# A two-layer transformer kernel: feed-forward quarters due in four other quads, expert tiles as a stream of their own

### Which function is being tuned?

```python
xn = _layernorm(x)
x = x + causal_attention_16_heads(xn) + top1_of_8_experts(xn)          # layer 0
xn = _layernorm(x)
v = log_map(project(xn))                                               # layer 1: attention with a metric
g = eta + 0.1 * tanh(tanh((xn - mu) @ W1.T + b1) @ W2.T + b2)
a = softmax((v @ Wq.T * abs(g)) @ (v @ Wk.T).T / 4) @ (v @ Wv.T)       # by head, no mask
f = butterfly(gelu(butterfly(xn @ W_exp + b_exp) + up_bias)) @ W_con   # 256 -> 1024 -> 256
x = x + project(project(mu) + 0.1 * a @ Wo.T) + f + b_con + down_bias
```

### What does the change do?

Before, the quarters 0 and 1 of an L1 block are due in the third and fourth quad of the L0 block ahead of it, and 2 and 3 in the first and second quad of its own. After, quarter 0 is due in the fourth quad of the L0 block, 1, 2 and 3 in the first, third and fourth quad of the L1 block, and its second quad has none. The first block of the closing pair keeps its places; the last block has 0 in the quad ahead of it, and 1, 2 and 3 in its first, third and fourth. Expert tiles keep their quads but move from the bulk stream to the stream tiles, those of an L1 block's third quad starting a quarter of a quad later, and those of an L0 block's second quad being spread over the whole quad instead of half. The metric is due over 0.4 to 1.2 instead of 0.4 to 1.0.

```diff
--- before.py
+++ after.py
@@ -505,21 +505,26 @@
         if q == 1 and more:
             links = norm_b(nb) + (router_stages(nb) if layer_of(nb) == 0 else []) + four("values", nb)
         chain += spread(links, n + 0.05, n + 0.95)
-        parts = []
-        if q in (2, 3) and more:
-            parts = ffn_stages(nb, q - 2) if layer_of(nb) == 1 else expert_stages(nb, 4 * (q - 2), 4 * (q - 1)) if bi else []
-        if q == 0:
-            parts = ffn_stages(bi, 2) + (ffn_stages(bi, 3) if pair else []) if layer_of(bi) == 1 else expert_stages(bi, 8, 12) if bi > 1 else []
-        if q == 1 and not pair:
-            parts = ffn_stages(bi, 3) if layer_of(bi) == 1 else expert_stages(bi, 12, NTILE) if bi > 1 else []
+        if more and layer_of(nb) == 1:
+            if q == 1:
+                metric += spread(metric_stages(nb), n + 0.4, n + 1.2)
+            if nb == NBL - 2 and q >= 2:
+                bulk += spread(ffn_stages(nb, q - 2), n + 0.2 * (3 - q), n + 1)
+            elif q == 3:
+                bulk += spread(ffn_stages(nb, 0), n, n + 1)
+        if layer_of(bi) == 1:
+            if pair:
+                bulk += spread(ffn_stages(bi, 2) + ffn_stages(bi, 3), n, n + 1) if q == 0 else []
+            elif q != 1:
+                bulk += spread(ffn_stages(bi, max(q, 1)), n, n + (0.9 if q == 3 else 1))
         if bi <= 1:
             tiles += spread(expert_stages(bi, 4 * q, min(4 * q + 4, NTILE)), n, n + 1)
+        elif layer_of(bi) == 0 and q <= 1:
+            tiles += spread(expert_stages(bi, 8 + 4 * q, min(12 + 4 * q, NTILE)), n, n + 1)
+        elif more and layer_of(nb) == 0 and q >= 2:
+            tiles += spread(expert_stages(nb, 4 * (q - 2), 4 * (q - 1)), n + (0.25 if q == 2 else 0), n + 1)
         if q == 2 and layer_of(bi) == 0 and bi > 1 or q == 3 and bi <= 1:
             tiles += spread(combine_stages(bi), n + 0.3, n + 1)
-        turn = q == 1 and more and layer_of(nb) == 1
-        bulk += spread(parts, n, n + (0.5 if turn else 1.0))
-        if turn:
-            metric += spread(metric_stages(nb), n + 0.4, n + 1.0)
     last = (NP_ - 1, 1, TT - 1)
     second += spread([("product", last), ("heads", last[:2])], NP_, NP_ + 0.1)
     chain += spread(finish_stages(NBL - 1), NP_, NP_ + 1)
```

### What did one profiled run look like?

How to read it: one execution, slowest core, us unless ns; L and a number is a source line. 1 busy time by engine, 2 the same in 40 slices (tenths; PEclk the granted TensorE clock), 3 DMA queues, 4 the chain that set the end, 5 groups by cost and what they waited for, 6 DMA issues and landing times.

```text
span 4502.6 us, 60574 instructions
## 1 busy us (share of the span) xinstructions
PE 4063.8 (90%) x21688; PEld 1886.1 (42%) x21688; DVE 3112.3 (69%) x6463; ACT 2327.8 (52%) x4381; POOL 961.6 (21%) x1075
## 2 busy tenths in 40 slices
PE   3666889999899989999999999999899999999997
PEld 2223345434444345443454344443354434444442
DVE  5998747766577765776676765777657765776773
ACT  0213445555455654556445654556545564465665
POOL 5457311111211122110221112110221112211100
PEclk9758899999999999999999999999999999999999
DMA  5434424234221333223222342213432232221210
GB/s 157 88 88 117 81 62 70 39 74 95 43 29 36 76 83 51 40 44 71 68 39 47 61 86 52 29 42 70 83 51 39 45 71 68 39 48 15 32 22 10
DMA packets 161646, 265.88 MB, mean 59 GB/s; under 512 B 32194, under 2 KB 83650, under 8 KB 157635
## 3 DMA queue, kind: packets, MB, share of 16 engines
q1 hardware_dynamic: 155202, 245.22, 28.5%
q0 software_dynamic: 6144, 16.79, 1.5%
HBM read 114.85 MB, written 44.83 MB: 35 GB/s over the span
## 4 chain that ended last, share of the span: by engine, by line
PE 66%; DVE 13%; DMA 7%; issue 5%; ACT 3%; SPq 3%; POOL 3%; POOLq 0%; DVEq 0%; ACTq 0%
PE pv L899 15%; PE score L880 13%; PE max L912 12%; DVE maxes L1191 4%; PE fill L1036 4%; PE fill L971 4%; PE fill L1026 4%; DVE hid L1512 3%; PE fill L1016 2%; PE fill L1000 2%; PE fill L1008 2%; DMA moved<-sorted_y,place 2%; PE fill L960 2%; ACT prob L1073 2%; PE fill L933 2%
## 5 line engine op out<-in xcount | busy, mean ns | idle before, releaser
L1073 ACT ACTIVATE prob<-score 128x512 f32<-128x512 f32 (+3 forms) x3584 | 1842.9, 552 | 1517.5 <-PE score L880 1499.8
L1191 DVE TENSOR_REDUCE maxes<-max 128x1 f32<-128x512 f32 (+3 forms) x3584 | 2050.3, 626 | 600.9 <-PE max L912 403.8
L912 PE MATMUL max<-kstack,qstack 96*128 96x512 bf16 (+3 forms) x3584 | 1157.9, 369 | 169.9 <-DVE maxes L1191 155.2
L880 PE MATMUL score<-qstack,kstack 99*128 99x512 bf16 (+3 forms) x3584 | 1203.7, 367 | 54.4 <-ACT prob L1073 41.5
L899 PE MATMUL pv<-prob,values 128*17 128x512 f32 (+3 forms) x7168 | 893.4, 571 | 34.6 <-POOL prob L1567 32.9
L880 PEld LDWEIGHTS score<-qstack,kstack 99*128 99x128 bf16 x3584 | 331.6, 99 | 864.2 <-ACT prob L1073 597.8
L912 PEld LDWEIGHTS max<-kstack,qstack 96*128 96x128 bf16 x3584 | 347.9, 99 | 705.6 <-DVE maxes L1191 443.8
L1567 POOL TENSOR_SCALAR_AFFINE_SELECT prob<-prob 128x512 f32<-128x512 f32 x256 | 166.6, 651 | 998.4 <-ACT prob L1073 998.3
L1581 POOL TENSOR_SCALAR part<-rest 128x512 bf16<-128x512 f32 x128 | 79.8, 624 | 880.1 <-DVE rest L1432 874.5
L899 PEld LDWEIGHTS pv<-prob,values 128*17 128x17 f32 x7168 | 120.3, 96 | 336.1 <-issue 251.4
L1036 PE MATMUL fill<-wcon,hid 128*128 128x256 f32 x1024 | 260.9, 384 | 0.0
(11 more groups left out here) (174 smaller groups left out, 3581.4 us busy)
## 6 DMA issues: line engine op xcount, KB each, us to landing
qstack<-part SPq DMA_DIRECT2D x384, 128.0 KB, 6.5
kstack<-part SPq DMA_DIRECT2D x384, 128.0 KB, 7.0
w_tile<-in_expert_w SPq DMA_DIRECT2D x120, 384.0 KB, 3.1
x_tile<-sorted_x SPq DMA_DIRECT2D x120, 128.0 KB, 3.1
sorted_y<-y_tile SPq DMA_DIRECT2D x120, 128.0 KB, 1.7
acc<-in_x SPq DMA_DIRECT2D x8, 1024.0 KB, 5.5
x_scratch<-acc SPq DMA_DIRECT2D x32, 256.0 KB, 2.1
acc<-x_scratch SPq DMA_DIRECT2D x8, 1024.0 KB, 4.8
```

Of the source, the lines that this page charges most:

```text
L880: pe.matmul(c.score[n_score % N_SCORE][:, c0:HALF], c.kstack[slot][0:SROWS + MROWS, j, kt * P:(kt + 1) * P], c.qstack[slot][0:SROWS + MROW ...
L912: m = pe.matmul(bank[:, 0:width], c.qstack[slot][0:SROWS, j, t * P:(t + 1) * P], c.kstack[slot][0:SROWS, j, half * HALF:half * HALF + widt ...
L1073: act.activation(c.prob[step_ % 2][:, j, c0:HALF], c.score[n_score % N_SCORE][:, c0:HALF], ACT.Exp, scale=SCALE).then_inc(s["act_exp"], 1)
L1191: dve.tensor_reduce(c.maxes[n % 2][:, half, j, t:t + 1], c.max[n_max % N_MAX][:, 0:width], AX, ALU.max, negate=True).then_inc(s["dve_max"], 1)
```

### How fast was the old version?

| | |
|---|---|
| median of 3 runs | 4497.3 us (4497.14 to 4499.3) |
| profiled execution | 4504.37 us, span 4502.6 us |
| TensorE busy, mean granted clock | 4063.8 us (90%), 0.953 |
| VectorE, ScalarE, GpSimd busy | 3112.3 (69%), 2327.8 (52%), 961.6 us (21%) |
| chain that ended last | PE 66%, DVE 13%, DMA 7%, issue 5%, ACT 3% |

### What happened to the run time?

Change in run time: -0.89%.

The changed kernel takes 4458.99 us (4454.02 to 4465.87) where the one before takes 4498.3 us: a ratio of 0.9911, 95% interval 0.9898 to 0.9923, some 39 us faster. The direction was forecast; the size was not (4485 us, some 13 us less than before), and the reasons turned out to be others.

What follows compares the result with a forecast made beforehand. The prediction took TensorE to bound the kernel where the change acts. It summed 4497 - 10 (idle end filled) - 10 (shorter expert-row waits) + 8 (quarters leaving idling quads) = 4485 us, range 4437 to 4530.

Steps and rivals of the forecast that it cites:

- Quarters leave a layer-0 third and a layer-1 second quad: Already idling quads lose feed-forward quarters to layer-1 quads with no room: 1 to 1.5 us a round, about 8 us lost.
- A quarter in the kernel's last quad: At the kernel's end, idle TensorE absorbs most of a 16.2 us quarter: about 10 us saved, once.
- Shorter waits for the expert rows: Later tiles in their own stream save 1 to 2 us a round, about 10 us over seven rounds.
- The layer-1 quads that take quarters over have no room: In the layer-1 stretch at 2045 us TensorE is busy 34.87 of 35 us, so moved quarters find no idle time.
- +8: Term for quarters leaving already idling layer-0 third and layer-1 second quads: about 8 us added to the time.
- the two gains of 10 us: About 10 us from filling the kernel's idle end, about 10 us from shorter TensorE waits for expert rows.
- The strongest way to the other side: Emptied quads, limited by VectorE's in-order chain, idle 5 us more a round, clock falling: about 4522 us; slower's chance 0.32.

### Why the forecast had the direction right and the reasons wrong

Quads and blocks are counted as the kernel does: quarter 2 is the third of the four feed-forward parts of a layer-1 block, and the desk is the list scheduler that orders all stages when the kernel is built. Time lost on TensorE is, for each matmul, the time to the next one's start beyond the usual time of its kind, summed over a round of a layer-1 and a layer-0 block.

**Main cause.** At the start of a layer-1 block, the second half of feed-forward quarter 2 (the matmuls behind its gelu) no longer runs ahead of the output projections of the layer-0 block. It is one stage of eight pieces that keeps nearly all other filled-in stages waiting until it is through. With it out of the way the projections start 12 instead of 36 us into the block, the store, load, norm and router behind them come 25 us earlier or more (the next block's first statistics 45 instead of 70 us into the block, its router 67 instead of 98), and TensorE idles 3.7 instead of 6.4 us in the first two quads of the block and loses 26.2 instead of 29.8 us there. In all a round loses 104.3 instead of 111.7 us. Two kernels with the same tile stream and the same metric window, apart in the quarters' due times alone, show what this order is worth: with the second half of quarter 2 behind the projections the kernel took 4448.04 us, with it ahead 4496.89 us, and 5.9 of the 7.0 us a round between them were lost in those two quads. Quarters 0 and 1 run within 10 us of the same places in both; quarter 3 runs later in the slower one, but over all eight kernels its place does not go with the time. The four kernels of this study that have it behind, the changed one among them, took 4443 to 4478 us, the four that have it ahead, with the kernel before, 4496 to 4570 us.

**Two more parts of the 39 us.** The change also puts quarter 3 late, due in the fourth quad, and that costs: with the metric's old window the kernel took 4477.58 us with quarter 3 due there and 4448.04 us with it due in the second quad, with the longer window 4458.99 us (the change) and 4443.39 us with it due in the third. The metric's longer window gives some 15 to 19 us back (4477.58 to 4458.99 us). In a row: 4496.34 us with the tiles' own stream alone, 4448.04 with quarter 2 behind the projections as well, 4477.58 with quarter 3 late, 4458.99 with the longer window.

**Quarters leave a layer-0 third and a layer-1 second quad, where TensorE already idles: 8 us lost, said the forecast.** This step failed. It took the due times for places. The desk runs whatever is ready when no work with an earlier due is, and so the layer-0 third quad kept a whole quarter (32 of 32 matmuls of its second half, before and after). A kernel whose dues were to free the layer-1 second quad still had the quarter there and took 4569.98 us. The second quad did lose its quarter, and TensorE idled less there, not more: 0.3 us a round instead of 5.6. What the forecast counted as a small loss in the first two layer-1 quads was the largest gain of any half block. The late quarter 3 has its price where it went: the third and fourth quad lost 26.0 us a round, against 22.6 with it due one quad earlier.

**A quarter in the kernel's last quad, where TensorE idles, was to save 10 us.** This failed for the same reason. From the turn of the last maxima on, the first 35 us ran the same 151 matmuls, with the last gelu 151 us ahead of the end instead of 169. The last block became 3.7 us longer, and the clock granted in its last stretches was 0.92 and 0.82 instead of 1.00 and 0.89. The gap was there; nothing was sent into it.

**Shorter waits for the expert rows, through later tiles in a stream of their own, were to save 10 us.** The waits of TensorE did shrink, from 36.1 to 21.7 us, more than forecast. But the tiles' own stream alone shrinks them to 25.1 us and the time stays where it was (0.998 to 1.0001), and the kernel with quarter 2 behind the projections has 29.0 us of them at 4448.04 us. A wait of TensorE that ends earlier was not worth its length here: with the tiles' stream alone a round lost 111.1 us in all, against 111.7.

**The layer-1 quads that take quarters over have no room, since TensorE is busy 34.87 of 35 us in a stretch there (in a fourth quad).** This held: the third and fourth quad took over most of a quarter of 16.2 us and grew from 112.8 to 125.6 us together in the round shown, with some more time lost than before (26.0 against 24.1 us).

**The sum.** Right in sign by luck: +8 stood where the main gain came from, neither of the two gains of 10 us was seen, and the metric's window had no term. The strongest way to the other side, emptied quads in which TensorE idles while VectorE waits in order, named something that the traces show, VectorE held by a load and TensorE idle behind it; but it was present before, and the change took part of it away. The clock beside it hardly changed: in the first two layer-1 quads TensorE stands at 1.2 GHz for 7.5 us a round, before for 8.2.

**What stays open.** Why the metric's longer window helps: with the old one the changed kernel's trace has 30.7 us a round at 1.2 GHz instead of 23.9, but that execution is 14 us above its median, and a kernel with the old window and an earlier quarter 3 took 4448.04 us, so the window isn't needed for the gain. What on VectorE and ScalarE holds TensorE up: the wait for the load is 1.9 instead of 6.3 us after the change, but it is 2.0 us with the tiles' own stream alone too, at 4496.34 us. There, with the statistics at 81 us, TensorE idles 6.5 us a round in the first two quads, 3.2 of it until a row maximum is done on VectorE and 2.9 until an exponential is done on ScalarE. How far the norm and the router stand behind that wasn't separated by a run. And not traced are the 5.6 us less lost in the four layer-0 quads and the 9.4 us gained ahead of the fifth block.

### What carries over to other kernels?

A due time in a list scheduler is a priority, not a place: before pricing a move, look up in the trace where the work runs now, and expect it to run early whenever it is ready. Filler that isn't urgent should stand behind the start of a long chain (store, load, norm, router), above all where a stage of several pieces keeps others out until it is done. Later is not always better, though: the quarter that was put last cost 16 to 30 us. And a shorter wait is no gain by itself: the load's wait fell from 6.3 to 2.0 us in a kernel that was not faster, so it is the whole chain that has to come early.

### What did the runs show of the hardware?

TensorE's busy share hid most of this: of 38.5 us less span, 30.7 were "busy". The time between starts of matmuls, against the usual one of their kind, put 111.7 us of a 525.1 us round down as lost, where idle time by the profile was 28.9. Due times and streams alone, with the same instructions, moved the kernel over a range of 4443 to 4570 us, 2.8%.
